# Whole-tile weight quantisation, and the casts of the layer norms on ScalarE, in an adaLN transformer layer

**Trace summary.** How to read it: one execution, slowest core, us unless ns; L and a number is a source line. 1 busy time by engine, 2 the same in 40 slices (tenths; PEclk the granted TensorE clock), 3 DMA queues, 4 the chain that set the end, 5 groups by cost and what they waited for, 6 DMA issues and landing times.

```text
span 8702.9 us, 72342 instructions; the slowest of 8 cores (8628.9 to 8702.9 us)
## 1 busy us (share of the span) xinstructions
PE 4861.2 (56%) x23948; PEld 2389.3 (27%) x23948; DVE 3177.4 (37%) x6016; ACT 1002.4 (12%) x2077; POOL 62.4 (1%) x109
## 2 busy tenths in 40 slices
PE   0700035665656656666566575665666656657566
PEld 0700013222422233223322152223322332214222
DVE  0033343154323543254315532444325331543244
ACT  0000011110111011111111011101111111101110
POOL 0000000000000000000000000000000000000000
PEclk9999986787768876887688776886688768877688
DMA  9444431233113320332023311331033303331133
GB/s 108 154 160 164 164 102 39 59 75 97 39 34 75 90 73 22 78 85 87 31 66 75 90 50 31 80 87 63 24 76 85 97 21 72 72 87 50 32 78 93
DMA packets 1040665, 667.55 MB, mean 77 GB/s; under 512 B 806960, under 2 KB 938160, under 8 KB 1024176
## 3 DMA queue, kind: packets, MB, share of 16 engines
q1 hardware_dynamic: 1025520, 537.09, 23.8%
q0 software_dynamic: 14784, 125.84, 6.0%
HBM read 646.09 MB, written 67.11 MB: 82 GB/s over the span
## 4 chain that ended last, share of the span: by engine, by line
PE 40%; DMA 24%; DVE 19%; issue 10%; ACT 5%; another core or an unknown queue 3%; DVEq 1%; ACTq 0%; SPq 0%; POOL 0%; POOLq 0%
PE pA L594 5%; PE pB L594 4%; PE pA L1070 3%; PE pB L1076 3%; DVE sbd L686 3%; DMA wbigB<-scr_fc 3%; DMA wbigB<-scr_g 2%; DMA wbigA<-scr_g 2%; DVE vtmp L1162 2%; DVE vtmp L497 2%; PE pB L942 2%; PE bcA L263 2%; PE pB L921 2%; DMA wbigA<-scr_proj 2%
## 5 line engine op out<-in xcount | busy, mean ns | idle before, releaser
L951 DVE SCALAR_TENSOR_TENSOR vtmp<-pA,c_projb_f,afm 128x512 f32<-128x512 f32 x32 | 24.0, 751 | 1065.3 <-PE pA L942 1065.3
L447 PE MATMUL bcA<-amid,onescol_b 128*1 128x512 bf16 x256 | 101.7, 568 | 521.4 <-DVE amid L440 521.4
L1070 PE MATMUL pA<-mmin,wbigB 128*128 128x512 bf16 x1024 | 257.0, 389 | 139.2 <-DMA wbigB<-scr_g 105.9
L349 PE MATMUL bcB<-onecol_f,trA 128*1 128x1 f32 x6 | 0.6, 163 | 593.7 <-DVE prep_r L338 593.7
L1094 DVE TENSOR_TENSOR gu<-pB,gt 128x512 f32<-128x512 f32 x256 | 177.0, 692 | 422.4 <-PE pB L1076 422.4
L1070 PE MATMUL pA<-mmin,wbigA 128*128 128x512 bf16 x1024 | 256.4, 389 | 132.2 <-DMA wbigA<-scr_g 96.0
L263 PE MATMUL bcA<-siluc,gfm 128*128 128x1 f32 x768 | 164.1, 352 | 241.0 <-DMA gfm<-wmod 241.0
L1092 ACT ACTIVATE sig<-gt 128x512 bf16<-128x512 f32 x256 | 161.6, 631 | 1125.6 <-DVE gt L1089 1125.5
L1076 PE MATMUL pB<-mmin,wbigA 128*128 128x512 bf16 x1024 | 252.6, 391 | 60.5 <-DMA wbigA<-scr_u 60.1
L1076 PE MATMUL pB<-mmin,wbigB 128*128 128x512 bf16 x1024 | 252.4, 391 | 60.6 <-DMA wbigB<-scr_u 59.9
L594 PE MATMUL pA<-mmin,wbigB 128*64 128x256 bf16 x1536 | 229.3, 294 | 40.0 <-ACT mmin L507 40.0
(11 more groups left out here) (234 smaller groups left out, 8870.6 us busy)
## 6 DMA issues: line engine op xcount, KB each, us to landing
gfm<-gB POOLq DMA_DIRECT2D x32, 1024.0 KB, 6.1
gfm<-uB POOLq DMA_DIRECT2D x32, 1024.0 KB, 6.0
gfm<-dB POOLq DMA_DIRECT2D x32, 1024.0 KB, 5.9
wbigB<-scr_fc SPq DMA_DIRECT2D x128, 256.0 KB, 2.9
wbigA<-scr_fc SPq DMA_DIRECT2D x128, 256.0 KB, 2.9
wbigB<-scr_g SPq DMA_DIRECT2D x128, 256.0 KB, 2.8
wbigA<-scr_u SPq DMA_DIRECT2D x128, 256.0 KB, 2.8
wbigA<-scr_g SPq DMA_DIRECT2D x128, 256.0 KB, 2.8
```

Of the source, the lines that this page charges most:

```text
L1070: ev_mg = p.op("tensor", (lambda oc, kc, wbg_, slg: lambda t: t.matmul(out=pslot(slg), lhsT=wbg_[:, kc * 128:(kc + 1) * 128], rhs=mmin[:, ...
```

**Old kernel.**

| what | before |
|---|---|
| time, median of 2 runs | 8709.97 us (8702.59 to 8717.34) |
| the profiled execution: time, span of its slowest core | 8704.68 us, 8702.9 us |
| spans of the 8 cores | 8628.9 to 8702.9 us |
| busy: TensorE matmul, VectorE, ScalarE | 56%, 37%, 12% of the span |
| quantisation of the three weights (with both passes) | about 406 to 1187 us |
| chunks 2 and 3, from load of x to load of x | 943 us, 935 us |

**Computes.**

```python
h = _layernorm(x) * (1 + ca) + sa
x = x + ga * attn_ref(h, ...)     # inside: layer_norm(h); q, k, v; linear attention; o;
                                  # layer_norm; gelu(x @ fc.T) @ proj.T
h = _layernorm(x) * (1 + cb) + sb
x = x + gb * ffn_ref(h, w_gate, w_up, w_down)

def _weight_quant(w):             # w_gate, w_up: [4096, 1024]; w_down: [1024, 4096]
    scale = 1.0 / clip(mean(abs(w)), 1e-5)
    return clip(round(w * scale), -1, 1) / scale

def _layernorm(x):
    return (x - mean(x)) / sqrt(var(x) + 1e-5)
```

**Patch.** The second pass of the quantisation works a whole 128x2048 tile with one scaling instruction, one clipping instruction and one store of 512 KB. Its staging tiles lie in `gfm`, where before they were four small tiles and two wider ones borrowed from later stages; the waits that protected the borrowed tiles go, and in the first chunk every GELU now waits for the end of the preparation, where before only those from output block 16 on did. In `emit_ln` the bf16 copy and the square move from VectorE to ScalarE. The core of the diff:

```diff
@@ prep_quant, second pass
-                for h in range(4):
-                    evi = p.op("vector", (lambda buf, sw_col, h: lambda v: v.tensor_scalar(
-                        out=prep_iv[h], in0=buf[:, 512 * h:512 * (h + 1)],
-                        scalar1=swb[:, sw_col:sw_col + 1],
-                        scalar2=None, op0=ALU.mult))(buf, sw_col, h),
-                        deps=(evd, ev_swb, evo), sig=True)
-                    evc = p.op("vector", (lambda h: lambda v: v.tensor_scalar(
-                        out=prep_bv[h // 2][:, 512 * (h % 2):512 * (h % 2) + 512],
-                        in0=prep_iv[h], scalar1=1.0, scalar2=-1.0,
-                        op0=ALU.min, op1=ALU.max))(h),
-                        deps=(evi, st_last[h // 2]), sig=True)
-                    if h % 2 == 1:
-                        evo = p.op("sync", (lambda r, c0, h: lambda s: s.dma_start(
-                            out=dst[128 * r:128 * (r + 1),
-                                    c0 + 1024 * (h // 2):c0 + 1024 * (h // 2) + 1024],
-                            in_=prep_bv[h // 2][:]))(r, c0, h),
-                            deps=(evc,), dma="q")
-                        st_last[h // 2] = evo
+                evi = p.op("vector", (lambda buf, sw_col: lambda v: v.tensor_scalar(
+                    out=prep_i[:], in0=buf[:], scalar1=swb[:, sw_col:sw_col + 1],
+                    scalar2=None, op0=ALU.mult))(buf, sw_col),
+                    deps=(evd, ev_swb, evo), sig=True)
+                evc = p.op("vector", lambda v: v.tensor_scalar(
+                    out=prep_b[:], in0=prep_i[:], scalar1=1.0, scalar2=-1.0,
+                    op0=ALU.min, op1=ALU.max), deps=(evi,), sig=True)
+                evo = p.op("sync", (lambda r, c0: lambda s: s.dma_start(
+                    out=dst[128 * r:128 * (r + 1), c0:c0 + 2048], in_=prep_b[:]))(r, c0),
+                    deps=(evc,), dma="q")
                 evq_hist.append(evo)
@@ emit_ln
-        evc = p.op("vector", lambda v: v.tensor_copy(out=xbf[:], in_=src[:]),
+        evc = p.op("scalar", lambda s: s.activation(out=xbf[:], in_=src[:],
+                                                    func=AF.Identity),
                    deps=dep_all, sig=True)
-        evs = p.op("vector", lambda v: v.scalar_tensor_tensor(
-            out=x2bf[:], in0=src[:], scalar=1.0, in1=src[:], op0=ALU.mult, op1=ALU.mult),
+        evs = p.op("scalar", lambda s: s.activation(out=x2bf[:], in_=src[:],
+                                                    func=AF.Square),
             deps=dep_all, sig=True)
@@ GELU of fc, first chunk
-                ([prep_done["d"]] if (ci == 0 and oc >= 16) else []), sig=True)
+                ([prep_done["d"]] if ci == 0 else []), sig=True)
```

More of the change, by code:

```diff
@@ L203, in build_nc @@
     prep_r = sb("prep_r", [128, 18])
-    prep_iv = [trA[:, :].bitcast(I32), rsxg_t[:, :].bitcast(I32),
-               sxb2_t[:, :].bitcast(I32), scaleb_t[:, :].bitcast(I32)]
-    prep_bv = [gtr[0][:, :].bitcast(BF16), gtr[1][:, :].bitcast(BF16)]
     pP = [psal("pA", [128, 1024]), psal("pB", [128, 1024])]
@@ L370, in prep_quant @@
         evq_hist = []
-        st_last = [None, None]
         i = 0
@@ L928, in build_nc @@
                 bias=cb["fcb_f"][:, oc:oc + 1]))(oc, sl),
-                deps=[ev_mm] + ev_const +
-                ([prep_done["d"]] if (ci == 0 and oc >= 16) else []), sig=True)
+                deps=[ev_mm] + ev_const + ([prep_done["d"]] if ci == 0 else []), sig=True)
             mmfree[sl] = ev_e
@@ L987, in build_nc @@
                     out=trA[:], in0=hfm[:, 0:chunk], in1=hfm[:, chunk:2 * chunk],
-                    op=ALU.max), deps=[evs_h2[0], evs_h2[1], evs_h2[-1],
-                                       prep_done["d"] if ci == 0 else None] +
+                    op=ALU.max), deps=[evs_h2[0], evs_h2[1], evs_h2[-1]] +
                     ([("dq0", p.counts["dq0"]), ("dq1", p.counts["dq1"])] if DBG else []),
@@ L1021, in build_nc @@
             out=rsxg_t[:], in_=bcp[1][:, 0:chunk], func=AF.Identity),
-            deps=(ev_rgb, prep_done["d"] if ci == 0 else None), sig=True)
+            deps=(ev_rgb,), sig=True)
         bank_r("bc1", ev_rgt)
@@ L1086, in build_nc @@
                 dep_p1.append(ev_prod[-2])
-            if ci == 0 and oc < 2:
-                dep_p1.append(prep_done["d"])
             ev_p1 = p.op("vector", (lambda slg, gt: lambda v: v.tensor_tensor(
@@ L1136, in build_nc @@
             out=sxb2_t[:], in_=bcp[0][:, 0:chunk], func=AF.Identity),
-            deps=(ev_sxb2, prep_done["d"] if ci == 0 else None), sig=True)
+            deps=(ev_sxb2,), sig=True)
         bank_r("bc0", ev_sxt2)
@@ L1153, in build_nc @@
             out=scaleb_t[:], in_=bcp[1][:, 0:chunk], func=AF.Identity),
-            deps=(ev_scb, prep_done["d"] if ci == 0 else None), sig=True)
+            deps=(ev_scb,), sig=True)
         bank_r("bc1", ev_sct)
```

**Predicted.** The prediction took the quantising pass to be bound by a chain of waits for stores, ahead of the first chunk. It summed 8710 - 125 (quantising) + 16 (layer norms) = 8601, said as 8605 us, range 8545 to 8690.

**Outcome.** Faster: a run takes 2.0% less time than it did.

| what | before | after |
|---|---|---|
| time, median | 8717.02 us (10 runs, 8698.93 to 8775.01) | 8558.26 us (11 runs, 8539.63 to 8588.29) |
| ratio to before, 95% interval | | 0.9803 (0.9779 to 0.9828) |
| the profiled execution: span of its slowest core | 8702.9 us | 8576.0 us |
| issue of the first chunk's load of x, mean of 8 cores | 1183.2 us | 1026.2 us |

The medians differ by 158.8 us. The load of x that opens the first chunk is issued 157.0 us earlier, so the gain lies ahead of the first chunk, in the preparation. From that load to the end of its span a core took 7480.0 us before and 7492.3 us after (means of the 8 cores in the two profiled executions), so nothing was gained there.

What follows compares the result with a forecast made beforehand.

Steps and rivals of the forecast that it cites:

- The loop: Quantising pass: a chain of scale, clip, store and wait; one of two store waits a tile goes, all saving on the path.
- The size of the saving: Quantising pass: a tile falls from 11.4 us to 8.8 us (7.4 to 9.6), saving 48 x 2.6 = 125 us.
- what the second half of the store adds: Quantising pass, 512 KB store: after the shared load, at 7.4 us, it adds at most the 2.2 us of a store alone.
- The layer norms: Copy and square on ScalarE: second sums start at about 7.3 us instead of 6.77; 32 x 0.5 = 16 us lost.
- The stricter wait of the first GELU: First chunk: the GELU wait for the preparation costs nothing, since the preparation is over by then.
- The other side: Large store and instructions fill the same 11.4 us; ScalarE takes 4.1 us a pass, 32 norms lose 1.4 us each: 8755 us.

**Why the prediction was right, and which of its terms were not.**

The prediction was 8605 us, in a range of 8545 to 8690; measured were 8558.26 us, a ratio of 0.9803 to the kernel before. It gave a chance of 0.91 to a change within 2%; the ratio lies just inside that, and its interval (0.9779 to 0.9828) reaches past it. The main cause is one removed wait in the loop that quantises the weights tile by tile: before, the second half of a tile was not scaled until the store of the first half had landed. With that wait alone taken out, and the four quarters, the two stores of 256 KB and the layer norms left as they were, the kernel took 0.9854 (0.9813 to 0.9895) of the time before, and a tile's mean period fell from 11.3 to 8.1 us; the whole change has 8.0 us.

**The loop, and where it lies.** The prediction read the loop as a chain of scale, clip, store and wait, with two waits for stores in a tile, one of which goes, and said that all of the saving is on the path, since VectorE begins the first chunk after the preparation. Both held: the load that opens the first chunk is issued 157.0 us earlier, and the time fell by 158.8 us.

**The size of the saving.** The prediction gave a tile 7.4 to 9.6 us, took 8.8 us without saying why, and had 48 x 2.6 = 125 us saved. It was 8.0 us, and 48 x 3.3 = 158 us were saved. The term that was too large is what the second half of the store adds: 1.4 us in the 8.8, at most 2.2 us in the bound, which is the whole landing time of a store alone. Such a time is mostly a part that does not grow with the bytes: the quickest store of 256 KB landed after 2.0 us, the quickest of 512 KB after 2.6 us, so the second half adds 0.6 us.

In the loop it is the same. Before, the first store landed 0.65 us after the load that it shares the DMA with, 7.0 us into the tile; the whole store of 512 KB landed 1.24 us after it (medians of 39 tiles; the first two and the last of each pass are left out). The load itself landed at 6.9 us in place of 6.4. So 7.04 + 0.59 + 0.54 gives 8.17 us, where the landing of the whole store was at 8.16 us; with the short first tile of each pass the mean period is 8.0. That the prediction's 7.4 and 0.6 also add up to 8.0 is chance: 7.4 came from the longest of the five tiles that its rows span, the others have 6.9 to 7.2, and it had no term for the slower load. What the wait had cost is more than itself: the scaling and clipping of the second half (1.9 us) and the landing of its store (2.1 us) stood behind the first store's landing, and now they run under the load, but for the last 1.24 us.

The Trainium skill, "DMA: Bandwidth & Descriptors", section "Anatomy of one DMA — SWDGE (gpsimd) path", gives one DMA a fixed cost of about 2.0 us, mostly the receipt of the last write. The split agrees in kind; the 1.4 us estimated here, for stores that SyncE issues, is smaller.

**What it was not.** VectorE's work on a tile fell from 3.8 to 2.6 us, and this is no part of the gain: with the quarter instructions put back into the changed kernel and one store kept, the time was 0.9811 (0.9789 to 0.9833) of before, and a tile took 7.2 us. More work on VectorE cost nothing there, as the store that follows it landed the sooner: 3.2 us after its issue in place of 5.3 (medians).

**The layer norms.** The prediction lost 16 us there: 0.5 us in each of 32 norms, because copy and square take longer on ScalarE. TensorE sums the copy (the first sums) and then the square (the second sums) over the features. The start of the second sums did move by 0.5 us, from 6.77 to 7.27 us after the copy's start. But with the norms' part alone the ratio was 1.0004 (0.9983 to 1.0024), and the norms did not get longer: from the start of the copy to the first row statistic a norm took 9.80 us before and 9.81 us after, the mean over 32 norms and 8 cores. The prediction stopped at the start of the second sums and took their duration as fixed. They took 2.92 us before and 2.42 us after in the same mean, so they gave back the 0.5 us. In the norm below the granted clock shows why they are shorter: the view by stretches, of the kernel after, first sums and second sums; the columns are TensorE, its weight loads, VectorE, ScalarE and GpSimd busy with their counts, then the granted clock, the DMA share and GB/s.

```profile
1994.80:1998.30 3.50, 3.50 (x9) 0.88 (x9) 0.00 (x0) 3.35 (x1) 0.00 (x0) 0.50 1.02 374
1998.30:2000.80 2.50, 2.47 (x9) 0.67 (x8) 0.00 (x0) 0.00 (x0) 0.00 (x0) 0.76 0.63 245
```

The same two stretches of the kernel before:

```profile
2141.10:2144.60 3.50, 3.50 (x8) 0.81 (x8) 3.50 (x1) 0.00 (x0) 0.00 (x0) 0.50 1.05 388
2145.40:2148.90 3.50, 3.50 (x8) 0.84 (x8) 0.00 (x0) 0.00 (x0) 0.00 (x0) 0.50 0.72 268
```

The sums of this norm start at half clock, 1.2 GHz, in both. After the change TensorE goes from the first to the second sums without a pause, and the granted clock rises within the second ones, to a mean of 0.76. Before, TensorE idled 0.76 us between them and the clock stayed at 0.50 through this norm. Over all norms and cores the pause was 1.14 us before and none after. What ScalarE loses, the clock gives back; the first sums also start 1.35 us later after the change (3.79 us after the copy's start in place of 2.44), and no run tells that shift from the closed pause.

**The stricter wait of the first GELU.** It was said to cost nothing, and that held. In the kernel after the first GELU starts at 1463.0 us, more than 400 us after the last store of the preparation is issued at 1029.3 us, so it does not wait.

**The other side.** The way to 8755 us, in which the large store fills the old 11.4 us and ScalarE takes 4.1 us a pass, did not come: a tile took 8.0 us and a pass of ScalarE 3.62 us. The prediction's two wrong terms, 33 us too little saved and 16 us lost that were not, point the same way, so the range held without one error hiding another.

**What to carry to other kernels.**

In a loop of load, compute and store, count the waits for a landed store on the chain, not the bytes or the instructions. Ask of each wait what it protects: here the scaling waited for the store issued last, although it writes another tile than the one being stored, and taking one such condition away did nearly all that the rewrite did. The changed kernel still has one: its scaling waits 5 to 6 us a tile for the store of the tile before, which reads only what the clipping writes. What it would give to move that wait to the clipping was not tried. When work moves to an engine that is slower by a little, read on to the end of the stage: here the matmuls behind it followed each other without a pause, at a higher granted clock, and gave back the half microsecond.

**What the runs showed of the hardware that was not expected.**

A store that was issued later landed earlier in the tile. The views of the loads of 1 MB give their time to landing, in order: the kernel before, the whole change, the kernel before with the wait in the middle of the tile taken away, and the changed kernel with quarter instructions.

```profile
DMA to landing us min/median/max: 5.1/5.9/7.3
...
DMA to landing us min/median/max: 5.1/6.5/9.0
...
DMA to landing us min/median/max: 5.1/6.3/8.0
...
DMA to landing us min/median/max: 5.2/5.4/7.4
```

The whole-tile kernel issues its 512 KB store about 2.7 us into the tile and it lands after 5.3 us (median), and the next load of 1 MB takes 6.5 us. With quarter instructions the store is issued about 3.9 us in and lands after 3.2 us, and the load takes 5.4 us. In the kernel without the mid-tile wait, whose first store goes out 2.0 us into the tile, the load takes 6.3 us. So an early store goes with a slower load. In all three the tile's last store lands 1.24 to 1.29 us after the load (medians of 39 tiles), and in none of these tiles does the load land last: the length of the tile follows the landing of the load, though the wait that ends it is the store's. Why load and store together take longer when the store starts early was not tried.

GpSimd's issue of a load took 0.53 us at the shortest, 0.69 us beside quarter instructions and 0.96 us beside the 1.29 us scaling of a whole tile. The Trainium skill, "SBUF — State Buffer", section "Who interferes with whom", says that VectorE in a two-port mode and GpSimd block each other, the second waiting until the first is through. The longer issue agrees with that, as the issue overlaps the scaling and ends 0.1 us after it; no row shows in which mode VectorE ran. It is not what makes the load slow, for with the mid-tile wait alone taken away the issue is 0.69 us and the load still takes 6.3 us.
